# Sorting edges: PSUM inputs for VectorE's one-hots, comparisons and second scan, and edge columns dealt out anew

**Profile.** How to read it: one execution, slowest core, us unless ns; L and a number is a source line. 1 busy time by engine, 2 the same in 40 slices (tenths; PEclk the granted TensorE clock), 3 DMA queues, 4 the chain that set the end, 5 groups by cost and what they waited for, 6 DMA issues and landing times. The chain is left out here.

```text
span 7227.1 us, 78608 instructions
## 1 busy us (share of the span) xinstructions
PE 3794.4 (53%) x18079; PEld 2658.6 (37%) x18079; DVE 3740.0 (52%) x10105; ACT 873.9 (12%) x2426; POOL 4626.9 (64%) x4365
## 2 busy tenths in 40 slices
PE   3465988836566656257980653333323333335555
PEld 1133543224444444244650343333323333332533
DVE  9997479987777777730129542222232222224501
ACT  0001310002222222121110310000000000002110
POOL 0584777887777777567776647777757777770022
PEclk9875998557777777658995865555555555555577
DMA  1000100013333334302221011111131111121023
GB/s 45 1 1 15 50 15 3 1 40 96 92 91 92 91 91 89 64 20 82 71 61 28 12 19 26 26 26 26 26 28 26 25 26 26 26 25 3 0 68 87
DMA packets 259596, 296.12 MB, mean 41 GB/s; under 512 B 122924, under 2 KB 192744, under 8 KB 259416
## 3 DMA queue, kind: packets, MB, share of 16 engines
q0 software_dynamic: 157216, 209.78, 14.7%
q1 hardware_dynamic: 102200, 84.17, 3.9%
HBM read 243.73 MB, written 49.92 MB: 41 GB/s over the span
## 5 line engine op out<-in xcount | busy, mean ns | idle before, releaser
L509 POOL DMA_INDIRECT sorted<-row,slot x1455 | 1688.8, 1161 | 874.1 <-issue 462.7
L1318 POOL DMA_INDIRECT conv_got<-gcn_table,conv_slot x1760 | 1707.5, 970 | 666.1 <-issue 535.9
L1345 PE MATMUL conv_ps_sum<-conv_got,conv_member 128*128 128x64 f32 x3520 | 863.7, 427 | 1447.6 <-DMA conv_got<-gcn_table,conv_slot 1445.5
L1345 PEld LDWEIGHTS conv_ps_sum<-conv_got,conv_member 128*128 128x128 f32 x3520 | 783.6, 328 | 1527.7 <-issue 1500.5
L1419 POOL DMA_INDIRECT attend_got<-hs,other x928 | 1028.8, 1109 | 347.9 <-issue 269.0
L1360 DVE TENSOR_TENSOR work<-work,conv_ps_sum 128x64 f32 x1760 | 383.6, 218 | 1644.3 <-PE conv_ps_sum L1345 1517.9
L1507 PE MATMUL attend_ps_sum<-attend_got,attend_memberF 128*128 128x264 f32 x1856 | 666.1, 520 | 453.7 <-DVE attend_got L1561 246.8
L1507 PEld LDWEIGHTS attend_ps_sum<-attend_got,attend_memberF 128*128 128x128 f32 x1856 | 449.6, 255 | 616.4 <-DVE attend_got L1561 525.3
L1333 ACT COPY conv_slot<-other 128x4 int32 (+1 forms) x440 | 84.2, 193 | 2199.6 <-DMA conv_got<-gcn_table,conv_slot 2120.8
L1337 DVE TENSOR_TENSOR conv_member<-ramp,local 128x512 f32<-128x512 f32 x440 | 312.1, 710 | 0.1
L1816 POOL DMA_INDIRECT chosen_rows<-work,choose_place x49 | 48.2, 983 | 368.2 <-DVEq L2412 353.6
(11 more groups left out here) (523 smaller groups left out, 6417.4 us busy)
## 6 DMA issues: line engine op xcount, KB each, us to landing
conv_got<-gcn_table,conv_slot POOLq DMA_INDIRECT x1760, 2.5
sorted<-row,slot POOLq DMA_INDIRECT x1455, 2.2
experts_w<-in_L_ffn_w SPq DMA_DIRECT2D x16, 1024.0 KB
attend_got<-hs,other POOLq DMA_INDIRECT x928
X<-in_x SPq DMA_DIRECT2D x2, 6144.0 KB
expert_rows<-route_zero SPq DMA_DIRECT2D x1, 7808.0 KB, 26.3
hs<-l_rows SPq DMA_DIRECT2D x48, 132.0 KB
experts_x<-expert_rows SPq DMA_DIRECT2D x16, 384.0 KB
```

Source lines behind the costliest of these rows:

```text
L509: pool.indirect_dma_start(out=k.graph[n].slots, out_offset=bass.IndirectOffsetOnAxis(ap=k.slot[n][:, c:c + 1], axis=0), in_=k.row[n][:, c: ...
L1318: pool.indirect_dma_start(out=self.got[b][:, j, :], out_offset=None, in_=self.table, in_offset=bass.IndirectOffsetOnAxis(ap=self.slot[b][: ...
L1345: last = self.nc.tensor.matmul(ps_sum[j][:, 0:self.width], self.member[b][:, j, :], self.got[b][:, j, :], start=True, stop=True)
```

**Starting point.**

| | before |
|---|---|
| time, median of 3 runs | 7259.75 us (7256.9 to 7271.57) |
| profiled execution, its own time | 7228.76 us |
| its span | 7227.1 us |
| GpSimd busy | 4626.9 us (64%) |
| TensorE busy | 3794.4 us (53%) |
| VectorE busy | 3740.0 us (52%) |
| scatters (line 509) | 1455, busy 1688.8 us, 962 to 99966 ns each |
| first scatter of the ranking stage | 235.7 us |
| scan with all ones (line 458) | 98, 1919 ns each, 188.1 us |
| comparisons in the tile (line 821) | 128, busy 145.4 us |
| sort one-hots (line 833) | 232, busy 139.8 us |
| degree one-hots (lines 397, 399) | 170 each, busy 67.5 and 137.0 us |

**Computes.**

```python
edge_index = stack([src, dst]); xn = layernorm(x)
x = x + gat(xn, edge_index, W, a) + lambda_mix(xn)       # 8 heads, softmax over the edges of each src
x = x + switch_ffn(layernorm(x))                         # 8 experts, top 1, capacity 977
xn = layernorm(x)
# gcn_conv: out = segment_sum((x @ W)[src] * dinv[src] * dinv[dst], dst) + b
x = x + tanh(gcn_conv(relu(gcn_conv(xn, W1)), W2)) + linear_attention(xn)
x = x + topk_ffn(x)                                      # the best 3124 tokens
```

**Patch.** The ramp that the degree one-hots are compared with, and the ones that the scan multiplies by, are copied to a PSUM tile once and read from there (the ones as a broadcast column). In the ordering stage the keys are copied into two PSUM banks of the permutation, and the sort's ramp into a bank of the ranks, before they are read. The first graph's columns go 270, 128, 82, 50 and 135 to the stages (190, 128, 82, 50 and 155 before), and 185 are left to the permutation, 37 groups (245, 49 groups before). The second graph's go 170, 170, 360, 100 and 50 (120, 170, 360, 150 and 50 before).

```diff
--- before.py
+++ after.py
@@ -42,10 +42,10 @@
 BATCHES = TILES[0] // BT
 assert BATCHES * BT == TILES[0] and BP * 2 == BT
 
-SENT0 = (190, 318, 400, 450, 605)
+SENT0 = (270, 398, 480, 530, 665)
 assert (ET - SENT0[-1]) % GRP == 0
 
-SENT1 = (120, 290, 650, 800, ET)
+SENT1 = (170, 340, 700, 800, ET)
 
 SPARE = (P - EP) * ET
 HEADS, HD = 8, 32
@@ -386,17 +386,17 @@
 
 
 
-    def __init__(self, nc, k, ph, name, hi, lo):
-        self.nc, self.k, self.hi, self.lo = nc, k, hi, lo
+    def __init__(self, nc, k, ph, name, hi, lo, ramp):
+        self.nc, self.k, self.hi, self.lo, self.ramp = nc, k, hi, lo, ramp
         self.is_hi = [ph.sb(f"{name}_is_hi{b}", [EP, GRP, NB], BF16) for b in range(2)]
         self.is_lo = [ph.sb(f"{name}_is_lo{b}", [EP, GRP, P], BF16) for b in range(2)]
 
     def make(self, g, b):
 
         cols = bass.ds(g * GRP, GRP)
-        self.nc.vector.tensor_tensor(self.is_hi[b][:, :, :], self.k.ramp_b[0:EP, 0:NB].unsqueeze(1).to_broadcast([EP, GRP, NB]),
+        self.nc.vector.tensor_tensor(self.is_hi[b][:, :, :], self.ramp[0:EP, 0:NB].unsqueeze(1).to_broadcast([EP, GRP, NB]),
                                      self.hi[:, cols].unsqueeze(2).to_broadcast([EP, GRP, NB]), ALU.is_equal)
-        return self.nc.vector.tensor_tensor(self.is_lo[b][:, :, :], self.k.ramp_b[0:EP, 0:P].unsqueeze(1).to_broadcast([EP, GRP, P]),
+        return self.nc.vector.tensor_tensor(self.is_lo[b][:, :, :], self.ramp[0:EP, 0:P].unsqueeze(1).to_broadcast([EP, GRP, P]),
                                             self.lo[:, cols].unsqueeze(2).to_broadcast([EP, GRP, P]), ALU.is_equal)
 
 
@@ -455,7 +455,7 @@
         def run(b):
             dve.wait_ge(self.block_ok, b + 1)
             wait_past(dve, self.place_ok, b - 1)
-            v.tensor_tensor_scan(w.upto[b % 2][:, :], w.all_ones[:, :], w.in_block[b % 3][:, :], 0.0,
+            v.tensor_tensor_scan(w.upto[b % 2][:, :], w.all_ones, w.in_block[b % 3][:, :], 0.0,
                                  ALU.mult, ALU.add).then_inc(self.upto_ok, 1)
 
         def put(b):
@@ -519,12 +519,13 @@
         lo = ph.sb("lo", [EP, ET], BF16)
         zeros = ph.sb("zeros", [P, NB], BF16)
         free = ph.sb("free", [P, max(TILES) // 4])
-        hots = OneHots(nc, k, ph, "by_dst", hi[1][:, :], lo[:, :])
+        ps_ramp = ph.ps("ps_ramp", [P, 512])
+        hots = OneHots(nc, k, ph, "by_dst", hi[1][:, :], lo[:, :], ps_ramp)
         work = Buffers()
         work.in_block = [ph.sb(f"in_block{b}", [EP, ET], BF16) for b in range(3)]
         work.upto = [ph.sb(f"upto{b}", [EP, ET]) for b in range(2)]
         work.place = [ph.sb(f"place{b}", [EP, ET]) for b in range(2)]
-        work.all_ones = ph.sb("all_ones", [EP, ET], BF16)
+        work.all_ones = ps_ramp[0:EP, P:P + 1].to_broadcast([EP, ET])
         pair_block = ph.sb("pair_block", [P, TILES[0] // 2])
         degrees, block1 = ph.sb("degrees", [NB, P]), ph.sb("block1", [1, TILES[1]], I32)
         ps_off, ps_tot, ps_count = ph.ps("ps_off", [P, 512]), ph.ps("ps_tot", [P, 512]), ph.ps("ps_count", [P, 512])
@@ -572,7 +573,8 @@
                 v.memset(free[:, :], 0.0).then_inc(free_set, 1)
                 v.memset(zeros[:, :], 0.0).then_inc(free_set, 1)
                 v.memset(k.X[:, NB - 1, :], 0.0).then_inc(x_zero, 1)
-                v.memset(work.all_ones[:, :], 1.0)
+                v.tensor_copy(ps_ramp[:, 0:P], k.ramp[:, 0:P])
+                link(v.tensor_copy(ps_ramp[:, P:P + 1], k.ones[:, 0:1]))
                 dve.wait_ge(loaded, 32)
                 dve.wait_ge(spare_ok, 4)
                 for n in range(2):
@@ -723,7 +725,9 @@
         payload = ph.sb("payload", [P, T, 2], F16)
         less = [ph.sb(f"less{b}", [CT, CH, P], BF16) for b in range(3)]
         is_rank = [ph.sb(f"is_rank{b}", [P, TGRP, P], F16) for b in range(3)]
-        ps_move = [[ph.ps(f"ps_move{q}_{h}", [P, 512]) for h in range(2)] for q in range(2)]
+        ps_moves = ph.ps("ps_move", [P, 4, 512])
+        ps_move = [[ps_moves[:, 2 * q + h, :] for h in range(2)] for q in range(2)]
+        key_ps2 = ps_moves[0:CT, 0:2, :].rearrange("p b (c e) -> p (b c) e", e=P)
         ps_turn = [ph.ps(f"ps_turn{q}", [P, 512]) for q in range(2)]
         ps_rank = [ph.ps(f"ps_rank{q}", [P, 512]) for q in range(2)]
         ps_sort = [ps_move[0][0], ps_move[0][1], ps_move[1][0], ps_move[1][1]]
@@ -816,21 +820,24 @@
                     v.scalar_tensor_tensor(out=key[:, c, :], in0=ps_turn[c % 2][0:CT, 0:P], scalar=float(P), in1=k.ramp[0:CT, 0:P],
                                            op0=ALU.mult, op1=ALU.add).then_inc(key_kept, 1)
                 dve.wait_ge(key_kept, CH)
+                link(v.tensor_copy(key_ps2, key))
                 for e in range(P):
                     wait_past(dve, less_used, e - 2)
-                    v.tensor_tensor(less[e % 3][:, :, :], key, key[:, :, e:e + 1].to_broadcast([CT, CH, P]), ALU.is_gt).then_inc(less_ok, 1)
+                    v.tensor_tensor(less[e % 3][:, :, :], key_ps2, key[:, :, e:e + 1].to_broadcast([CT, CH, P]), ALU.is_gt).then_inc(less_ok, 1)
                 dve.wait_ge(less_used, P)
                 flat_ranks = ranks.rearrange("p c e -> p (c e)")
                 for q in range(2):
                     last = v.tensor_copy(flat_ranks[:, 512 * q:512 * q + 512], ps_rank[q][0:CT, :])
                 last.then_inc(ranks_ok, 1)
+                dve.wait_ge(ranks_ok, 1)
+                link(v.tensor_copy(ps_rank[0][:, 0:P], k.ramp[:, 0:P]))
                 for c in range(CH):
                     dve.wait_ge(rank_ps, c + 1)
                     v.tensor_copy(rankT[:, c * CT:c * CT + CT], ps_turn[c % 2][:, 0:CT]).then_inc(rank_kept, 1)
                 dve.wait_ge(rank_kept, CH)
                 for t in range(SORT):
                     wait_past(dve, sorted_, t - 2)
-                    v.tensor_tensor(is_rank[t % 3][:, :, :], k.ramp_h[:, 0:P].unsqueeze(1).to_broadcast([P, TGRP, P]),
+                    v.tensor_tensor(is_rank[t % 3][:, :, :], ps_rank[0][:, 0:P].unsqueeze(1).to_broadcast([P, TGRP, P]),
                                     rankT[:, t * TGRP:t * TGRP + TGRP].unsqueeze(2).to_broadcast([P, TGRP, P]),
                                     ALU.is_equal).then_inc(hot_ok, 1)
                 dve.wait_ge(sorted_, SORT)
```

**Outcome.** About level: a run takes 0.42% less time than it did.

The changed kernel took 7234.45 us (median of 6 runs, 7231.15 to 7237.85) against 7265.17 us of the kernel before on the same chip (7256.9 to 7272.74): a ratio of 0.9958, 95% interval 0.9945 to 0.9971, or 31 us faster. On a second chip it took 7204.06 against 7228.74 us, 0.9963 (0.9948 to 0.9977).

The account below looks back on a forecast made before the run. Each stage was taken to end with the later of GpSimd's scatters and VectorE. The shorter permutation gave 51 us, less 10 for scatters and 2 for added copies: 39 us faster, 7221 us, range 7190 to 7256.

Parts of the forecast that it names:

- 12 groups of the permutation fewer: Ordering stage: 12 of 49 permutation groups go, 180 VectorE instructions or 240 matmuls, saving 51 us.
- the term for the scatters: Ordering stage: 135 scatters before the reload end some 12 us after the permutation; 10 us taken off.
- the 80 additional scatters: Ranking stage: they fit; 270 scatters take 365 us, ending near 600, before VectorE's one-hots near 626.
- What PSUM inputs do for GpSimd: Table start, scans, comparisons, sort: with one VectorE input in PSUM, about 36 to 39 scatters in 50 us.
- the sort's pace: Sort one-hots before the change: read as 1 scatter in 50 us, one scatter lasting 99.97 us.
- VectorE itself: VectorE operations: no gain from PSUM, the same operation taking 287 ns with a PSUM input and 292 ns without.
- The later layer's tables: Taking the second graph's 50 scatters out gives about nothing; VectorE and TensorE end that stage slightly after GpSimd.
- The strongest other outcome: PSUM operands don't free GpSimd: about 70 scatters left after the sort, 88 us against 51 saved, near 7300; slower: 0.14.

Follow-up runs that it names:

- the first pair of traces: Profiled executions of the kernel before and the whole change, traced before the follow-ups: spans 7227.1 us before and 7235.8 us after.

**Why the prediction was right in direction and range, and which steps missed.**

The forecast was 39 us faster, and 31 us came (7234.45 against 7265.17 us; 25 us on the second chip). That the whole equals the ordering stage's 31 us is in part luck: outside the convolutions, 8 us were lost ahead of that stage and 12 us gained behind it in the first pair of traces (7 and 5 us in the second), which roughly cancel, and the forecast had neither. What was gained behind it is not explained by any run.

The main cause: in the ordering stage 20 scatters fewer (135 in place of 155) have to land before the sorted table can be reloaded. They took 1.45 us each, so the reload is issued 195.0 us after the stage's first scatter in place of 224.3 us, and the stage takes 537.8 us in place of 568.8 us. With the new deal alone, without PSUM inputs, the reload came as early (193.9 us). With 20 scatters fewer again than in the changed kernel the stage fell to 527.0 us although the permutation grew by four groups, and VectorE's wait for the reload vanished.

**What the permutation gives.** The forecast took 12 groups of the permutation fewer, 51 us, as the gain, and took off 10 us because the scatters would end some 12 us after the permutation. VectorE's part of the permutation did end 51 us earlier in its stage (168 us in, 219 us before). But VectorE's idle time before the reloaded keys grew from 6.50 to 27.06 us, by 20.6 us. That is the step that failed: the term for the scatters was 10 us and measured 20.6. Its arithmetic was off too: at the forecast's own pace, 35 scatters in 50 us, 135 of them take 193 us, which is 25 us after the permutation's end and not 12. The kernel before was already held up by the reload, so the gain is what the scatters shed, 29 us, and not the permutation's 51 us less a remainder.

**The ranking stage.** The forecast had the 80 additional scatters fit at no cost and end near 600 us. They fit, but end at 620.5 us, and the stage ends 6.6 us later, a term that was left out. With the scan's ones in PSUM the 49 marks beside it take 529 ns in place of 359 ns, 8.3 us; the degree one-hots give a little back. With the ones alone put back in SBUF the marks took 363 ns again, but then the scatters ended last, 9.8 us later than with the whole change, and the stage was 2.8 us shorter, not 8. So the scan's PSUM input costs VectorE about what it gives GpSimd.

**What PSUM inputs do for GpSimd.** The forecast was 36 to 39 scatters in 50 us in all stretches. The comparisons came to 40 (22 before) and the degree one-hots to 40 (31 before, from 450 to 500 us). The second graph's scans stayed at 32 from 300 to 350 us (33 before) and came to 30 from 400 to 450 us (18 before). In the sort a scatter took 0.97 us in place of 1.50 us. The forecast read the sort's pace as 1 scatter in 50 us, which was one hung scatter of 99.97 us: the one after GpSimd's 3 us pause, 40.6 us into the sort. The changed kernel has no scatter so late in the sort, so that a PSUM input prevents such a hang there is not shown. The Trainium skill, page "SBUF — State Buffer", section "Who interferes with whom", says that a VectorE instruction with two SBUF inputs contends with a GpSimd instruction that reads SBUF, and one with at most one SBUF input, outside the two-port modes, doesn't. The trace agrees for the comparisons (22 to 40 scatters in 50 us), the degree one-hots (31 to 40) and the first 39 us of the sort (1.50 to 0.97 us a scatter). The same section of the Trainium skill counts tensor_scalar among the operations that can run in a two-port mode, and says that the instruction that comes first holds up the other. The slow marks (tensor_scalar, 529 ns) beside a freely starting scatter are in line with that; that the marks ran in such a mode is not shown by a row.

**VectorE itself.** It was to gain nothing, and didn't: 1215 ns a comparison (1217 before), 681 ns a sort one-hot (681).

**The later layer's tables.** Taking 50 scatters out of them was to give about nothing. From the first row gathered to the table's store the stage took 297.1 us before and 297.8 us after; GpSimd now waits 81.0 us behind it.

**The strongest other outcome.** It was PSUM inputs that free nothing, at 7300 us. How dear that is was shown by leaving them out: with the new deal alone the kernel took 7290.25 us against 7219.29 us, 71 us slower, since VectorE stood 43.15 us behind the ranking stage and 62.57 us behind the ordering stage. The forecast had priced the second of these, at 88 us, and left out the first. With the PSUM inputs alone it took 7225.42 us, a ratio of 1.0007 (0.9998 to 1.0017). Neither half gains; the PSUM inputs make room, and the deal uses it.

**What to carry to other kernels.**

Where two engines meet at a point such as a reload, look for a wait there before pricing work that is taken off one of them: only what the later one sheds counts. Here the scatters that GpSimd issues ran freely (0.97 us each) beside comparisons and one-hots with one input in PSUM, and such an input cost these operations nothing; it paid only once work was moved into the room it makes. A pace read from a window that holds one instruction is no pace: look at the instructions around it. The deal that is left unbalanced can be read from the waits: after the change GpSimd stood idle 120.1 us between ordering stage and attention, while VectorE waited 27.06 us for its scatters.

**What was not expected of the hardware.**

Freeing one operation of a repeating group can move the wait to another: a scatter that ran freely in the scan (0.97 us) met the mark, which took 0.53 us in place of 0.36, and the period of a block went from 3.12 to 3.30 us while the scatters per block stayed at two.

How the two engines fall into step counts as much as what they run. In the ranking, table and ordering stages of every trace GpSimd pauses about 3 us (2.98 to 3.20) before the 114th scatter of a graph. With two SBUF inputs on VectorE the pace can change at that point for good: from two scatters to one per block of the scans (1.05 and 1.47 us each before, 2.8 us behind it), and from 1.50 us each to one scatter of 98 to 100 us, up to the end of the sort, in both traces of the kernel before and in that of the new deal alone. With PSUM inputs the scatter behind the pause took 1.15 us in the scans and 0.96 us in the comparisons. Why GpSimd pauses, and why the pace changes then, is open.

The same code differs between settings and executions by more than the change brings: the kernel before took 7265.17, 7219.29 and 7228.74 us in three settings, and the two convolutions of the changed kernel 2334.5 us in one trace and 2299.1 us in another. Why was not tried.
